# Loading the convolution constants through the sync queue, and nine fillers instead of twelve

## The chip, the cores and the metric

The kernel is one program that runs on all 8 cores of one Trainium2 chip, each core with its own eighth of the batch; the cores exchange nothing. The metric is the device time in microseconds of the slowest core. Cores 0 to 3 form one die and cores 4 to 7 the other.

## The reference

The input `x` is 64 x 8192; each of the 64 rows is split into two channels of 4096 samples. The reference turns it into 128 tokens of 64 channels (a small convolutional tokenizer), and then adds four blocks to the token matrix one after the other: an attention over feature heads, a causal attention with a mixture of 8 experts, a ReLU attention, and a second mixture of 8 experts. The part that the change touches is the first stage of the tokenizer:

```python
h = jnp.stack([emb_sample, emb_task], axis=1)                 # B, 2, 4096
h = _maxpool(jax.nn.relu(_bn(_conv1d(h, w1, b1, 1, 1), g1, be1, m1, v1)), 8)
h = _maxpool(jax.nn.relu(_bn(_conv1d(h, w2, b2, 1, 1), g2, be2, m2, v2)), 4)
h = _self_attn(h, wq, bq, wk, bk, wv, bv, gamma)
h = _bn(_conv1d(h, w3, b3, 2, 1), g3, be3, m3, v3)
```

`_bn` is `(x - m) * (g * rsqrt(v + 1e-5)) + b`, so its scale can be folded into the convolution's weights. `w1` is 16 x 2 x 3, `w2` is 64 x 16 x 3.

## The kernel before

Each core handles 8 batch rows in two streams (u = 0 and 1) of four. All weights come in packs, one DMA and one semaphore (`landed[...]`) each. The first pack, `conv`, is 128 partitions x 303 floats: the taps of the first convolution (`w1t`), and for all three batch norms the columns `g`, `v`, `cb`, `cm` and so on. The input comes as four DMAs (`QUARTERS`), each of 48 partitions x 1024 floats (three shifted copies of 16 channel rows), with one semaphore each, in the order x_in0, x_in2, x_in1, x_in3.

The engines' first work, in order:

- ScalarE issues the load of `conv` (L960) on its own queue, loads its table for the square root, and then waits for `landed["conv"]`. It takes two square roots of the variances (L965, L967).
- SyncE issues the four loads of `x` (L429), then the packs conv2, tok, const, att, moe0 and moe1 (L425), without any wait. At the end of the program it stores the output (L442).
- VectorE clears some tiles, waits for the square root, and folds the scale into the first convolution's weights: reciprocal (L1121), product with g (L1123), product with w1t into `w1s` (L1125).
- TensorE runs `WARM_UP` = 12 matmuls on a tile of zeros (the fillers, L616) as soon as that tile is cleared, then waits for `w1s` (`fold_ready`), and runs the first convolution: 8 matmuls of 512 columns (L624), each into a PSUM bank of its own. The trace shows each float32 matmul as two records. Matmul 0 waits for x_in0, 1 for x_in2, 4 for x_in1, 5 for x_in3.
- VectorE reduces each of the 8 banks by a maximum over 8 columns (L1132), in the order of the matmuls, then rectifies half of it (L1137); ScalarE rectifies the other half after four reductions (L972).
- TensorE runs ten more fillers (`WARM_ON`, L629) after the first convolution, and then the second convolution (L669), which waits for all of the reductions, the rectified halves, and `w2_ready`: GpSimd folds the scale into w2 (L480) after the pack conv2 has landed.

After that the two streams are woven: the order of each engine's work is written out by hand in `ORDER`, as digits that say whose next piece follows, and `KEEP_WARM` says how many more fillers (L656) stand between the pieces. Nothing of this changes.

Of the kernel before, what the change touches and what calls it, by code (L numbers as in the profile page):

```python
# [53 lines left out]
NCH = HALF // 512  # L54
QUARTERS = (0, 2, 1, 3)

WARM_UP, WARM_ON = 12, 10
EPS = 1e-05
EPS_RMS = 1e-06
BIG = 3e38  # L60
# [43 lines left out]
def weave(order, *streams):  # L104

    for stream in streams:
        next(stream)  # L110
    for n in order:
        next(streams[int(n)], None)
    assert all(next(stream, "done") == "done" for stream in streams)
# [34 lines left out]
def build(nc, xtaps, srcs, out):  # L148
    ctx = ExitStack()
    with ctx:  # L150
# [3 lines left out]
        def sem(name):  # L154
            return ctx.enter_context(nc.semaphore(name))
# [22 lines left out]
        W, packs = {}, {}  # L178
# [7 lines left out]
        landed = {name: sem(f"landed_{name}") for name in PACKS}  # L186
# [235 lines left out]
        @block.sync  # L422
        def _(sp):
            def load(name):
                sp.dma_start(packs[name][:, :], srcs[name]).then_inc(landed[name], 16)  # L425

            for n in QUARTERS:
                r, at = 64 * (n // 2), HALF // 4 * (n % 2)
                sp.dma_start(xs[r:r + TAPS * 2 * B, at:at + HALF // 4], xtaps[n]).then_inc(x_in[n], 16)  # L429
            for name in ("conv2", "tok", "const", "att", "moe0", "moe1"):  # L430
                load(name)

            def store(u):
                for q in range(0, HB, 2):
                    yield

                    if q < POOLED:
                        sp.wait_ge(pooled[u], q + 2)
                    else:
                        sp.wait_ge(fin_ready[u], q + 2 - POOLED)  # L440
                    first = u * HB + q // 2
                    sp.dma_start(ov[:, first:first + PR + 1:PR, :], fin[u][:, q:q + 2, :]).then_inc(out_stored, 16)  # L442

            weave(ORDER["sync"], store(0), store(1))
            sp.wait_ge(out_stored, B // 2 * 16)
# [510 lines left out]

        @block.scalar
        def _(act):

            act.dma_start(packs["conv"][:, :], srcs["conv"]).then_inc(landed["conv"], 16)  # L960
            act.wait_ge(eps_ready, 1)

            A.activation(table_in[:, :], eps[:, :], ACT.Sqrt)
# [684 lines left out]
```

## Time and profile before

| | us |
|---|---|
| time before, median of 3 runs | 159.6 (159.56 to 160.56) |
| the profiled execution, device time | 159.45 |
| span of its slowest core (core 3), first to last instruction | 157.7 |
| spans of the eight cores | 155.9 to 157.7 |
| TensorE busy in the span | 144.4 (92%) |
| VectorE busy | 116.7 (74%) |

A profile is of one execution; times in it count from the start of the span. The device time lies 1.8 us above the span. "A <- B" in a row means that B released A's wait; x12 counts instructions. A row on a queue (SPq, ACTq) is the issue of a DMA by that engine's sequencer, not its transfer.

### The profile page before, as it was taken

What the parts mean: (1) busy time and instruction counts of PE and PEld (TensorE: products, weight loads), DVE (VectorE), ACT (ScalarE), POOL (GpSimd) and SP (SyncE); (2) the same over time, 40 slices, a digit from 0 to 9 for tenths busy, and PEclk for the clock granted to TensorE, in tenths of its full rate; (3) what the DMA queues carried; (4) which work ended last, traced back from release to release, by engine and by line L of the source; (5) the groups of instructions that cost most, each with busy time, mean ns of one, the idle gap of its engine ahead of it and who ended that gap; (6) DMA issues with size and microseconds to landing.
All of it is one profiled execution on the core that took longest, in us unless ns stands there. A gap on an engine that the chain in (4) does not pass through costs nothing.

```text
span 157.7 us, 2530 instructions; the slowest of 8 cores (155.9 to 157.7 us)
## 1 busy us (share of the span) xinstructions
PE 144.4 (92%) x896; PEld 106.0 (67%) x896; DVE 116.7 (74%) x310; ACT 62.9 (40%) x141; POOL 54.1 (34%) x100
## 2 busy tenths in 40 slices
PE   6798999977699969999999999999999989999970
PEld 2233537643267726878668777899999967689970
DVE  0384467799977769854749887769889697878984
ACT  3110295632112655745175646550002222199800
POOL 4371437225188570002580000000400736503672
PEclk9999999999999999999999999999999999999997
DMA  4999940000000000000000000000000000000002
GB/s 112 184 375 325 329 165 4 0 0 2 0 4 0 2 2 0 0 0 4 0 0 0 0 2 4 0 0 4 0 0 0 4 0 0 2 0 4 0 0 67
DMA packets 2364, 6.29 MB, mean 40 GB/s; under 512 B 1264, under 2 KB 1392, under 8 KB 2096
## 3 DMA queue, kind: packets, MB, share of 16 engines
q1 hardware_dynamic: 2208, 5.98, 12.9%
q10 hardware_dynamic: 144, 0.16, 0.3%
q8 instruction: 7, 0.11, 0.3%
q14 instruction: 5, 0.04, 0.1%
HBM read 5.87 MB, written 0.26 MB: 39 GB/s over the span
## 4 chain that ended last, share of the span: by engine, by line
PE 69%; DVE 20%; DMA 3%; ACT 3%; issue 3%; DVEq 0%
PE PS L843 13%; PE PS L865 8%; PE PS L656 8%; PE PS L862 5%; PE PS L806 4%; PE PS L951 4%; DMA pack_conv<-conv 3%; PE PS L785 3%; DVE h1raw L1132 3%; PE PS L936 3%; PE PS L669 3%; PE PS L646 2%; PE PS L759 2%; PE PS L795 2%; DVE hidden L1246 2%
## 5 line engine op out<-in xcount | busy, mean ns | idle before, releaser
L656 PE MATMUL PS<-zeros 128*128 128x512 bf16 x106 | 28.5, 379 | 0.0
L843 PE MATMUL PS<-FT,w13h 128*128 128x512 f32 x44 | 17.9, 407 | 0.0
L843 PE MATMUL PS<-FT,w13l 128*128 128x512 f32 x44 | 17.2, 391 | 0.0
L1430 DVE TENSOR_TENSOR hidden<-PS,gates 128x512 f32<-128x512 f32 x22 | 14.5, 686 | 3.5 <-ACT gates L1073 3.2
L865 PEld LDWEIGHTS PS<-pack_moe,hidden 128*128 128x128 f32 x128 | 17.0, 191 | 0.0
L865 PE MATMUL PS<-pack_moe,hidden 128*128 128x64 f32 x128 | 16.9, 265 | 0.0
L587 POOL TENSOR_TENSOR rstd<-var,neg_half 128x2 f32<-128x2 f32 x4 | 2.8, 701 | 38.6 <-DVE var L1176 38.6
L1073 ACT ACTIVATE gates<-PS 128x512 f32<-128x512 f32 x22 | 12.3, 599 | 9.1 <-PE PS L843 7.9
L656 PEld LDWEIGHTS PS<-zeros 128*128 128x128 bf16 x106 | 10.2, 102 | 7.0 <-issue 1.2
L1230 DVE TENSOR_TENSOR combined<-PS,WT 128x512 f32<-128x512 f32 x16 | 11.0, 688 | 3.2 <-PE PS L865 2.4
L862 PE MATMUL PS<-pack_moe,hidden 128*128 128x192 f32 (+1 forms) x48 | 12.0, 331 | 0.0
L843 PEld LDWEIGHTS PS<-FT,w13h 128*128 128x128 f32 x44 | 8.3, 188 | 2.6 <-ACT gates L1073 0.6
L1237 DVE TENSOR_REDUCE H<-combined 128x64 f32<-128x576 f32 x8 | 9.2, 1147 | 0.2
L843 PEld LDWEIGHTS PS<-FT,w13l 128*128 128x128 f32 x44 | 8.3, 188 | 1.4
L1390 DVE TENSOR_REDUCE nmx<-PS 128x4 f32<-128x512 f32 x8 | 5.5, 689 | 5.0 <-PE PS L785 5.0
L527 POOL TENSOR_TENSOR combined<-combined 128x256 f32<-128x256 f32 (+2 forms) x12 | 5.9, 502 | 9.2 <-DVE combined L1230 8.8
L951 PEld LDWEIGHTS PS<-pack_moe,hidden 128*128 128x128 f32 x64 | 8.5, 192 | 0.3
L951 PE MATMUL PS<-pack_moe,hidden 128*128 128x128 f32 x64 | 8.4, 274 | 0.0
L785 PE MATMUL PS<-hidden,ublk 128*128 128x512 f32 x16 | 8.2, 591 | 0.0
L806 PEld LDWEIGHTS PS<-va,hidden 128*128 128x128 f32 x64 | 7.8, 192 | 0.5 <-issue 0.5
L1049 ACT ACTIVATE hidden<-hidden 128x512 f32<-128x512 f32 x8 | 5.0, 630 | 7.7 <-DVE hidden L1394 7.6
L806 PE MATMUL PS<-va,hidden 128*128 128x17 f32 x64 | 7.7, 254 | 0.0
(223 smaller groups left out, 313.1 us busy)
## 6 DMA issues: line engine op xcount, KB each, us to landing
pack_moe<-moe SPq DMA_DIRECT2D x1, 1952.0 KB, 17.8
pack_att<-att SPq DMA_DIRECT2D x1, 1034.5 KB, 12.2
xw<-xtaps SPq DMA_DIRECT2D x4, 192.0 KB, 5.7
pack_const<-const SPq DMA_DIRECT2D x1, 546.0 KB, 9.3
pack_moe<-moe SPq DMA_DIRECT2D x1, 512.0 KB, 18.5
pack_tok<-tok SPq DMA_DIRECT2D x1, 386.0 KB, 7.6
pack_conv<-conv SPq DMA_DIRECT2D x1, 384.0 KB, 6.8
out<-hidden SPq DMA_DIRECT2D x4, 64.0 KB, 1.7
```

Source lines behind the costliest of these rows:

```text
L527: c.mark(P.tensor_tensor(tmp[u][:, q, 0:n, :], tmp[u][:, q, 0:n, :], tmp[u][:, q, n:2 * n, :], ALU.add))
L656: T.matmul(bank(u, n), zeros[:, 0:128], zeros[:, :], start=True, stop=True)
L785: T.matmul(o, ublk[u][:, t // 2, t % 2, :], kblk[u][:, t // 2, :, :], start=False, stop=True)\
L806: ins = T.matmul(bank(u, 0)[:, at:at + VW], pT[s % 2][u][:, h, :], va[u][:, s, h // (NH // NKV), :], start=True, stop=True)
L843: ins = T.matmul(bank(u, k % 3), w[:, j, n, :].bitcast(F32R), FT[u][:, :, :].bitcast(F32R), start=(m == 0), stop=(m == 1))
L862: T.matmul(o[:, es[0] * C:(es[-1] + 1) * C], hh[u][:, NE + t, q * NT:(q + 1) * NT], w2r[:, t, 0:len(es) * C], start=True, stop=False)
L865: ins = T.matmul(o[:, e * C:(e + 1) * C], hh[u][:, e, q * NT:(q + 1) * NT], w2[:, e, :], start=False, stop=(e == es[-1]))
L951: ins = T.matmul(o[:, j * 128:(j + 1) * 128], gg[u][:, j, q * NT:(q + 1) * NT], gw2[:, j, :], start=False, stop=(j == NK - 1))
L1073: A.activation(sa[j % 3][u][:, :], bank(u, 2 * j % 3), ACT.Silu).then_inc(act_ready[u], 1)
L1230: V.tensor_tensor(tmp[u][:, q, 0:NE, :], o.rearrange("p (e c) -> p e c", e=NE), WT[k - 1][u][:, q, :].unsqueeze(2).broadcast_to([128, NE, ...
L1237: return V.tensor_reduce(out=dst[:, q, :], in_=tmp[u][:, q, :, :].rearrange("p e c -> p c e"), axis=AX, op=ALU.add)
L1430: V.tensor_tensor(hh[u][:, j, :], bank(u, (2 * j + 1) % 3), sa[j % 3][u][:, :], ALU.mult)\
```

## The change

The load of `conv` moves from ScalarE to SyncE, where it is issued ahead of the four loads of `x`, and `WARM_UP` goes from 12 to 9.

```diff
-WARM_UP, WARM_ON = 12, 10
+WARM_UP, WARM_ON = 9, 10
...
+            load("conv")
             for n in QUARTERS:
                 r, at = 64 * (n // 2), HALF // 4 * (n % 2)
                 sp.dma_start(xs[r:r + TAPS * 2 * B, at:at + HALF // 4], xtaps[n]).then_inc(x_in[n], 16)
...
         @block.scalar
         def _(act):
-
-            act.dma_start(packs["conv"][:, :], srcs["conv"]).then_inc(landed["conv"], 16)
             act.wait_ge(eps_ready, 1)
```

On SyncE, at the start of the program, this is the difference (`-` before, `+` changed; `pack_conv` is written for both packs, 128x303 is `conv` and 128x768 is `conv2`, and line numbers past the inserted line are one higher):

```order
 L422 UNCONDITIONAL_BRANCH
-L429 DMA xw<-xtaps 48x1024 x4
+L425 DMA pack_conv<-conv 128x303
+L430 DMA xw<-xtaps 48x1024 x4
 L425 DMA pack_conv<-conv 128x768
 L425 DMA pack_tok<-tok 128x772
```

Every load of the queue now stands one place further back. On ScalarE, before, the first rows of the program are:

```order
L957 UNCONDITIONAL_BRANCH
L960 DMA pack_conv<-conv 128x303
L963 ACT_TABLE_LOAD
L963 ACTIVATE table_in<-eps 128x1
L965 ACTIVATE sroot<-pack_conv,eps 128x80
```

and with the change:

```order
L958 UNCONDITIONAL_BRANCH
L962 ACT_TABLE_LOAD
L962 ACTIVATE table_in<-eps 128x1
L964 ACTIVATE sroot<-pack_conv,eps 128x80
L966 ACTIVATE scol<-pack_conv,eps 128x3
```

The table load is now its first instruction; the square root L965 (now L964) waits for the same pack. On TensorE, before, the program begins with

```order
L616 MATMUL PS<-zeros 128x512 x12
L624 MATMUL PS<-xw,w1s 128x512 x8
L629 MATMUL PS<-zeros 128x512 x10
L669 MATMUL PS<-h,xw 128x512 x10
L679 MATMUL PS<-hidden,pack_tok 128x256
```

and with the change:

```order
L617 MATMUL PS<-zeros 128x512 x9
L625 MATMUL PS<-xw,w1s 128x512 x8
L630 MATMUL PS<-zeros 128x512 x10
L670 MATMUL PS<-h,xw 128x512 x10
L680 MATMUL PS<-hidden,pack_tok 128x256
```

Three fillers are gone from the front, and nothing else moved.

## Rows read from the trace of the kernel before

**Rows 1.** The page: span, and granted TensorE clock in 40 slices (9: 90% or more).

```profile
span 157.7 us, 2530 instructions; the slowest of 8 cores (155.9 to 157.7 us)
PEclk9999999999999999999999999999999999999997
```

**Rows 2.** Chain that ended last, core 3, first 20 us: start us, us, what.

```profile
0.74 5.22 DMA pack_conv<-conv
...
6.87 0.30 DVE w1s L1125
7.17 0.04 issue
7.22 1.18 PE PS L624 x4
8.40 2.63 DVE h1raw L1132 x5
...
13.90 2.87 PE PS L669 x12
```

**Rows 3.** Timeline of core 3: start us, us, instruction, [idle before <- releaser].

```profile
0.74 0.41 ACTq L960 DMA_DIRECT2D pack_conv<-conv  x1
0.74 1.77 SPq L429 DMA_DIRECT2D xw<-xtaps  x4
1.19 4.86 PE L616 MATMUL PS<-zeros 128*128 128x512 bf16 x12 [1.19 <-DVE zeros L1111]
...
7.22 3.70 PE L624 MATMUL PS<-xw,w1s 48*128 48x512 f32 x16 [1.16 <-DVE w1s L1125]
8.38 4.88 DVE L1132 TENSOR_REDUCE h1raw<-PS 128x64 f32<-128x512 f32 x8 [0.75 <-PE PS L624]
9.47 1.80 POOL L480 TENSOR_TENSOR xw<-pack_conv,srowg 128x768 f32<-128x768 f32 x1 [0.72 <-DMA pack_conv<-conv]
10.86 2.33 PE L629 MATMUL PS<-zeros 128*128 128x512 bf16 x10
```

**Rows 4.** Spans and mean granted clock of the cores.

```profile
core 1: 157.4 us, clock 0.997
...
core 3: 157.7 us, clock 0.994
core 4: 157.4 us, clock 0.995
...
core 6: 157.6 us, clock 0.994
core 7: 155.9 us, clock 0.997
```

**Rows 5.** Timeline of core 7, the square root and the first reduction.

```profile
4.23 0.36 ACT L965 ACTIVATE sroot<-pack_conv,eps 128x80 f32<-128x80 f32 x1 [1.56 <-DMA pack_conv<-conv]
...
6.77 4.87 DVE L1132 TENSOR_REDUCE h1raw<-PS 128x64 f32<-128x512 f32 x8 [0.90 <-PE PS L624]
```

**Rows 6.** Timeline of core 6, the same two rows.

```profile
5.55 0.36 ACT L965 ACTIVATE sroot<-pack_conv,eps 128x80 f32<-128x80 f32 x1 [2.89 <-DMA pack_conv<-conv]
...
7.94 4.88 DVE L1132 TENSOR_REDUCE h1raw<-PS 128x64 f32<-128x512 f32 x8 [0.75 <-PE PS L624]
```

**Rows 7.** Core 3, loads of x issued at 0.74 alone, at 0.74 and 1.18, at 1.59 and 2.1.

```profile
DMA to landing us min/median/max: 4.2/4.2/4.2
DMA to landing us min/median/max: 4.2/4.8/5.4
DMA to landing us min/median/max: 6.0/6.2/6.4
```

**Rows 8.** Core 6, the four loads of x together, issue to landing.

```profile
DMA to landing us min/median/max: 4.2/5.1/5.5
```

**Rows 9.** Core 3 by windows: engines' busy times, PEclk, DMA share, GB/s.

```profile
2.00:3.00 1.00, 1.00 (x4) 0.43 (x3) 0.00 (x0) 0.66 (x2) 0.13 (x4) 1.00 0.96 168
3.00:4.00 1.00, 1.00 (x4) 0.33 (x3) 0.00 (x0) 0.00 (x0) 0.00 (x0) 1.00 0.94 287
```

**Rows 10.** Timeline, the twelve fillers on core 1 and on core 5.

```profile
1.19 5.29 PE L616 MATMUL PS<-zeros 128*128 128x512 bf16 x12 [1.19 <-DVE zeros L1111]
...
1.19 4.11 PE L616 MATMUL PS<-zeros 128*128 128x512 bf16 x12 [1.19 <-DVE zeros L1111]
```

## Prediction

> **What bounds the kernel now.** I read the page first: the slowest core has a span of 157.7 us [rows 1]. Then the chain that ended last, because a change at the very front can only count if the chain begins there. It does [rows 2]: from 0.74 us it is the load of the convolution constants for 5.22 us, until 5.96; then the square root and the folding, with w1s begun at 6.87; the first convolution from 7.22; the eight reductions from 8.38 [rows 3]; the second convolution at 13.90. From the landing to the first reduction it is 8.38 - 5.96 = 2.42 us, of which 1.26 lie ahead of the first matmul and 1.16 behind its start. The twelve fillers run from 1.19 for 4.86 us, to 6.05, and TensorE then stands idle for 1.16 us [rows 3]: on core 3 they hide nothing.
>
> Next I compared cores, since they run one program and differ mostly in when this load lands. Core 7 has it at 4.23 and reduces from 6.77, core 6 at 5.55 and from 7.94, core 3 at 5.96 and from 8.38 [rows 2, 3, 5, 6]. Their spans are 155.9, 157.6 and 157.7 [rows 4]. What lies behind the first reduction is 149.1, 149.7 and 149.3 us: the same within 0.6, while the starts differ by 1.6. So a microsecond won ahead of the reductions is carried to the end almost whole; nothing later in the program takes it back. That is the strongest reading here, and the sum rests on it.
>
> **The change, part by part.**
>
> *The load of conv.* Before, it is issued at 0.74 on ScalarE's queue, at the same moment as the first load of x on SyncE's [rows 3]. The first load of x, though larger (48 x 4096 bytes, 192 KB, against 151.5), lands after 4.2 us, at 4.98 [rows 7]; conv after 5.22. Now conv has the place of the first load, is issued at the same 0.74 (one issue takes 0.41), and nothing stands beside it until the next issue, 0.4 later. What it will take there no row shows. Upper bound: 5.22, as now. Nearest row: the first load in that place, 4.2, that is 1.0 less on core 3. On core 6 the same comparison is 5.55 against 0.74 + 4.2 = 4.98 [rows 6, 8], 0.6 less. And conv is 40 KB smaller, which at the 168 to 287 GB/s moved in this stretch [rows 9] is 0.15 to 0.25 us less again. I take 0.2. So 1.2 on core 3, 0.8 on core 6. Lower bound: core 7's 3.5 us from issue to landing (4.23 - 0.74) [rows 5], less the time of the 192 KB that no longer share the engines, 0.7 to 1.1 us at the rates above, so a landing at 3.1 at the least. That far it would not be felt, as the next two paragraphs show; what ends the gain is x and, at 5.06, the fillers: 5.06 + 1.16 = 6.2 for the first reduction is 2.2 us less than now, and nothing can give more.
>
> The Trainium skill (DMA: Bandwidth & Descriptors, Queues, rings and completion order) says that a DMA engine takes turns between the queues that have work for it. By that rule conv now shares each engine with x's queue and after the change does not, which would give the same order of gain as the rows; the trace agrees in that two loads issued together, the smaller one on its own queue, landed 1.0 apart.
>
> *The loads of x.* They stand one issue further back: 0.41 to 0.44 us each. Is there slack? Matmul 0 needs x_in0. It lands at 4.98 now and its matmul starts at 7.22; moved by 0.44, or even to where conv lands today (5.96, when both are in), it is there when w1s is ready at about 4.76 + 1.26 = 6.0. Matmul 1 needs x_in2, issued at 1.18 and landed after 5.4, at 6.58 [rows 7]. Its reduction is due 0.6 (4.88 / 8) after the first one, and starts no sooner than 6.58 + 1.16 = 7.74. That is as if the first had started at 7.14. So on core 3 this wait is the next one: 8.38 - 7.14 = 1.24 us can be won if x_in2 does not move, 0.8 if it moves by its issue. The bytes ahead of it are the same as before (both loads), so I expect little movement: I take 0.2, a gain of 1.0. x_in3, after 6.4 us from 2.1, lands at 8.5: matmul 5 at 8.5 gives a reduction at 9.7, five places (3.0) behind a first one at 6.7, earlier than 7.14, so it does not bind.
>
> *The later packs.* Each is issued 0.44 later. The nearest need is conv2: GpSimd's folding starts at 9.47, just released by that load, and ends at 11.27, 2.6 us ahead of the second convolution at 13.90 [rows 2, 3]. With that at 12.9 and the folding at most 0.44 later (11.7) there are 1.2 us left. Cost nothing. ScalarE loses an issue of 0.41 ahead of its table load, which ends long before the pack lands. Nothing.
>
> *The fillers.* Twelve take 4.86 us on core 3 and 5.29 on core 1, about 0.43 each, which for 512 columns is the 1.2 GHz level; the ten after the first convolution take 2.33, or 0.23 each, the 2.4 GHz level [rows 3, 10]. (The granted clock reads full in both [rows 1, 9]; it is the pace that tells.) Nine at the slow pace end at 1.19 + 9 x 0.43 = 5.06. They must end before w1s is ready, at about 6.0 on core 3 and at 4.7 on core 7 if its landing of 4.23 also comes 0.8 earlier. There they would delay 0.4 on a core whose span is 1.8 below the slowest [rows 4]. Twelve would end at 6.05 to 6.48 and, with conv landing early, bind: taking three away keeps 0 to 0.5 us that the first part would otherwise lose on the slower cores.
>
> *The sum.* Spans expected: core 3, 157.7 - 1.0 = 156.7; core 6, 157.6 - 0.8 = 156.8; cores 1 and 4 stand at 157.4 and gain alike [rows 4]. The slowest is then 156.8, which is 0.9 below 157.7. The profiled execution was 159.45, 0.15 under the median of 159.6; against its own time 158.55, against the median **158.7 us**, 0.6% less.
>
> **The rivals.**
>
> *A. TensorE's clock is not up when the first convolution starts.* For: the work ahead of it is a quarter shorter, and with twelve fillers the rise came early on core 5 (4.11 us for all twelve) and not at all within core 1's (5.29) [rows 10]. Against: the idle time behind the fillers shrinks too, 6.0 - 5.06 = 0.9 us against 1.16, through which core 3's clock stayed up; and core 5's was up after some seven fillers (7 x 0.43 + 5 x 0.22 = 4.1). The price: a matmul of the first convolution takes 3.70 / 8 = 0.46 now, and twice that, 0.9, at the slow level, slower than the 0.6 of a reduction. If the rise only comes 5 us into the convolution (as long as core 1's fillers stayed slow), five matmuls are slow; then TensorE ends its eight at 6.0 + 5 + 1.4 = 12.4, the ten fillers end at 14.7, and the second convolution starts 0.8 later than the 13.90 of now: 160.4. If it does not rise before those fillers either, 7.2 + 4.3 us put it at 17.5, 3.6 later: 163.2. It decides once TensorE's last filler ends after 13.90, that is once more than four of the eight matmuls are slow (6.0 + 12 x 0.46 + 2.33 = 13.9), and a single core of eight is enough, since the slowest is what counts. This is the case on the other side. If only the first matmul is slow, 0.4 of the gain goes: 159.1, within the likeliest case's range.
>
> The Trainium skill (TensorE: Matmul & The Clock Gate, Part 1) says that the moment of the rise depends on the chip's own phase and not on a count of matmuls, so that the same kernel shows different counts. The trace agrees: cores 1 and 5 differ by 1.2 us over the same twelve. It makes this rival a chance for each core, not a fixed step.
>
> *B. The loads of x become the wait.* If x_in2 is held back by conv's whole transfer, 0.5 to 0.9 us by [rows 9], instead of 0.2, the first reduction is in effect at 7.14 + 0.9 = 8.04, and the gain on core 3 is 0.3: 159.3. For: DMA is near full use, 0.94 to 0.96, from 2 us on [rows 9]. Against: conv's bytes ran ahead of x_in2 already.
>
> *C. The move does nothing for the landing.* The Trainium skill (DMA: Bandwidth & Descriptors, Issuing engines are not separate DMA queues) says that DMAs issued by different engines run on the same 16 DMA engines, and that issuing on several saves only the sequencer's time. As a mechanism of this kernel: conv still waits on the same full engines and lands at 5.96, only x is issued 0.4 later, in its slack of over 2 us for x_in0 and 0.6 for x_in2, and the fillers go from idle time. Then 159.5. Against it stands the 1.0 us between two loads that were issued together [rows 2, 7].
>
> **How the numbers follow.** Likeliest, a gain of 0.5 to 1.5 us: 68%, own range 158.1 to 159.1. B, 12%: 159.1 to 159.4. C, 8%: 159.4 to 159.7. A, 7%: 159.8 to 163.2. A gain above 1.5, where conv lands at the low bound and x_in2 earlier as well (core 3's reductions then from 6.6): 5%, 157.8 to 158.1. The range 157.9 to 160.0 leaves out little of the last, and most of A's dear half; it also takes in that the three runs of before are spread over 1 us. A measurement of this kernel tells about 1% from no change, that is 158.0 to 161.2. Faster by over that needs 1.6 us: 10%. Slower by over it needs A at its dear end: 4%. Within: 86%.
>
> **What would show it.** In the changed kernel's profile of core 3: the square root starts at 4.6 to 5.0 and not 5.98; the fillers end near 5.06; the first matmul starts near 6.0 and the first reduction near 7.2; the first reductions have at most 0.3 of idle time between them, ended by x_in2's matmul; the second convolution starts near 12.9; and span less first reduction is still 149.1 to 149.7 on every core. Matmuls of the first convolution 0.9 apart would be A; a first reduction early with a gap of over 0.5 behind it B; a square root at 5.9 C. The forecast as a whole is wrong if what lies behind the first reduction grows.

## The result, and the profile after

| us | before | changed |
|---|---|---|
| median of 4 runs each, alternating | 159.58 (159.28 to 160.56) | 162.75 (162.69 to 162.82) |
| the profiled execution, device time | 159.45 | 162.69 |
| span of its slowest core | 157.7 (core 3) | 160.9 (core 4) |

The changed kernel is slower in this comparison: ratio 1.0188, 95% interval 1.0144 to 1.0232. The forecast of 158.7 us, range 157.9 to 160.0, is missed on the wrong side. (Every ratio here and further on leaves out executions over 1.5% above their kernel's fastest and those in which one die is over 1% longer at a lower granted clock, as happens now and then whatever the kernel; a slow core of the kind told of here can by itself put an execution there, and so I count cores beside the ratios.)

The page of the changed kernel, against [rows 1] (PEld is the loading of weights):

```profile
span 160.9 us, 2524 instructions; the slowest of 8 cores (155.6 to 160.9 us)
PE 149.5 (93%) x893; PEld 108.8 (68%) x893; DVE 116.5 (72%) x310; ACT 62.8 (39%) x141; POOL 53.8 (33%) x100
PEclk9999999999999999999999999999999999999998
```

VectorE's busy time has not moved (116.5 against 116.7); TensorE is busy for 5 us more although it has three matmuls fewer. So its matmuls got slower, and yet the granted clock reads full in every slice. The spans of the cores, against [rows 4]:

```profile
core 0: 156.9 us, clock 0.998
core 1: 155.7 us, clock 1.000
core 2: 160.8 us, clock 0.997
core 3: 155.8 us, clock 1.000
core 4: 160.9 us, clock 0.997
core 5: 155.6 us, clock 0.997
core 6: 155.9 us, clock 1.000
core 7: 155.9 us, clock 1.000
```

This is the row to see. Before, the cores lay between 155.9 and 157.7. Now six lie between 155.6 and 156.9, and two, one on each die, at 160.8 and 160.9, with nothing between. Core 3, the slowest before, has gained 1.9. In the other three executions of this comparison the slow cores were core 0, core 0 again, and core 6, at 160.9 to 161.0: one core each time, and not always the same. (In the second of these, cores 6 and 7 stood at 157.8 and 157.9 too.)

The timeline of core 3, a core that gained, against [rows 3]:

```profile
0.74 0.39 SPq L425 DMA_DIRECT2D pack_conv<-conv  x1
1.19 4.02 PE L617 MATMUL PS<-zeros 128*128 128x512 bf16 x9 [1.19 <-DVE zeros L1110]
...
3.53 0.36 ACT L964 ACTIVATE sroot<-pack_conv,eps 128x80 f32<-128x80 f32 x1 [1.30 <-DMA pack_conv<-conv]
...
5.14 4.57 PE L625 MATMUL PS<-xw,w1s 48*128 48x512 f32 x16
6.01 0.29 PEld L625 LDWEIGHTS PS<-xw,w1s 48*128 48x128 f32 x3 [0.37 <-DMA xw<-xtaps]
...
6.70 4.87 DVE L1131 TENSOR_REDUCE h1raw<-PS 128x64 f32<-128x512 f32 x8 [1.52 <-PE PS L625]
...
9.64 2.33 PE L630 MATMUL PS<-zeros 128*128 128x512 bf16 x10
...
12.22 4.56 PE L670 MATMUL PS<-h,xw 64*128 64x512 f32 x20 [0.25 <-DVE h L1136]
```

(L670 is the second convolution.) And the timeline of core 4, which ran the same program beside it:

```profile
1.19 4.02 PE L617 MATMUL PS<-zeros 128*128 128x512 bf16 x9 [1.19 <-DVE zeros L1110]
...
3.50 0.36 ACT L964 ACTIVATE sroot<-pack_conv,eps 128x80 f32<-128x80 f32 x1 [1.28 <-DMA pack_conv<-conv]
...
5.14 8.43 PE L625 MATMUL PS<-xw,w1s 48*128 48x512 f32 x16
...
7.25 0.69 DVE L1131 TENSOR_REDUCE h1raw<-PS 128x64 f32<-128x512 f32 x1 [2.10 <-PE PS L625]
...
13.50 3.86 PE L630 MATMUL PS<-zeros 128*128 128x512 bf16 x10
...
17.30 4.56 PE L670 MATMUL PS<-h,xw 64*128 64x512 f32 x20
```

The two are alike up to 5.14 us: the constants land at the same time, the nine fillers take the same 4.02 (0.43 each, the 1.2 GHz level). Then core 3 does its first convolution in 4.57 and core 4 in 8.43. That the clock is not up when the nine fillers end is the rule here and not the exception: seven of the eight cores took the full 4.02. Five of these have the full pace from the second matmul of the convolution on; the two slow ones, 2 and 4, do not. The view of line L625 gives the duration of one record (two of which make a float32 matmul, and they overlap) on each, core 4 first, then core 3:

```profile
L625 PE MATMUL PS<-xw,w1s x16: 1054/1057/1217, 5.1 to 12.5; 48*128 48x512 f32 x16
```

```profile
L625 PE MATMUL PS<-xw,w1s x16: 589/589/1093, 5.1 to 9.1; 48*128 48x512 f32 x16
```

Minimum, median and maximum in ns. Core 4's matmuls are slow to the last one, and even its next fillers take 3.86 for ten, against 2.33: 0.43 each at first. The clock was at the 1.2 GHz level until far into them, that is from the first filler at 1.2 us to about 16 us, while TensorE had hardly a pause (0.4 us behind the first matmul). The chain of waits of core 4 shows that this sets the end:

```profile
1.19 4.02 PE PS L617 x9
5.21 8.36 PE PS L625 x16
13.57 3.80 PE PS L630 x10
17.37 2.83 PE PS L670 x12
```

No reduction stands in it; in [rows 2] and on core 3 the reductions do. So the 3.2 us between the two slowest cores (core 4 now, core 3 before) come apart as follows. The first reduction starts at 7.25 instead of 8.38: 1.1 gained. From there to the second convolution it is 17.30 - 7.25 = 10.05 instead of 13.90 - 8.38 = 5.52: 4.5 lost. Behind that both have the same 143.6 to 143.8 us. Rounded, 4.5 - 1.1 - 0.2 = 3.2.

### The profile page after: what moved, and what is told of

Read it like the earlier page. It is cut to its first block, busy times and chain, and to the rows that moved or that the text cites. A ratio compares the mean times of both kernels' runs of the same rounds, so it can differ in the third digit from the quotient of the medians.

```text
span 160.9 us, 2524 instructions; the slowest of 8 cores (155.6 to 160.9 us)
## 1 busy us (share of the span) xinstructions
PE 149.5 (93%) x893; PEld 108.8 (68%) x893; DVE 116.5 (72%) x310; ACT 62.8 (39%) x141; POOL 53.8 (33%) x100
## 4 chain that ended last, share of the span: by engine, by line
PE 77%; DVE 16%; ACT 3%; issue 2%; DVEq 0%
PE PS L844 13%; PE PS L866 8%; PE PS L657 7%; PE PS L625 5%; PE PS L863 5%; PE PS L807 4%; PE PS L952 4%; PE PS L786 3%; PE PS L617 2%; PE PS L937 2%; PE PS L670 2%; PE PS L630 2%; PE PS L647 2%; PE PS L760 2%; PE PS L796 2%
## 5 line engine op out<-in xcount | busy, mean ns | idle before, releaser
L625 PE MATMUL PS<-xw,w1s 48*128 48x512 f32 x16 | 8.4, 1076 | 0.0
L1131 DVE TENSOR_REDUCE h1raw<-PS 128x64 f32<-128x512 f32 x8 | 5.2, 687 | 3.9 <-PE PS L625 3.9
```

What stands on the lines that cost most here:

```text
L625: T.matmul(PS[:, column(n), :], w1s[r, :], xs[r, at * 512:(at + 1) * 512], start=True, stop=True)\
```

## The experiments

My theory after the result: the load's move does what it should, and nine fillers are too short a stretch, so that the rise of the clock falls into the convolution, and on a core now and then it does not come there either. Rivals: the move itself does it (the convolution now starts at 5.1, into earlier loads of x), or both only together; later, that the number of fillers counts and not their length, or that the gaps in the convolution where it waits for x keep the clock down. All runs start from the changed kernel. The chips differ, so each kernel is compared with the kernel before on its own chip, and cores are called late when their span is 157.3 or more at a granted clock of at least 0.985, and dear at 160 or more. A late core is a sign of a low clock only where the work starts early. In the kernel before, whose load lands late, 27 of 144 cores on the fourth chip below pass the mark as well, at up to 157.7; none there is dear.

**The load moved alone.**

```diff
-WARM_UP, WARM_ON = 9, 10
+WARM_UP, WARM_ON = 12, 10
```

> The load of conv moved as in the changed kernel, but twelve fillers. Theory 1 (three fillers fewer is what leaves single cores at the 1.2 GHz level through the first convolution): no core stays low, every core's convolution begins where the fillers end, 5.3 to 6.3 us, and all spans are 155.5 to 157.0; the time is 158.0 to 158.8, 0.6% below before. Theory 2 (the early start of the convolution, with a wait for x between its matmuls, leaves them low): one or two cores at 160 or more again, time 162 to 163.

160.78 us against 160.94, ratio 0.9995 (0.9963 to 1.0027); no dear core. This is not known to be the chip of the first comparison, where the kernel before took 159.58, and the changed kernel itself was not run beside the four of this group. The twelve fillers now hold the convolution back, on core 4:

```profile
1.19 5.30 PE L617 MATMUL PS<-zeros 128*128 128x512 bf16 x12 [1.19 <-DVE zeros L1110]
...
6.42 3.70 PE L625 MATMUL PS<-xw,w1s 48*128 48x512 f32 x16
```

The move alone neither costs nor shows its gain on this chip. In the profiled execution cores 0 to 3 had a granted clock of 0.983 to 0.987 and spans of 157.3 to 158.1; the four others lay at 156.2 to 156.7.

**Nine fillers alone, the load where it was.**

```diff
-            load("conv")
...
+            act.dma_start(packs["conv"][:, :], srcs["conv"]).then_inc(landed["conv"], 16)
```

> The load of conv stays on ScalarE's queue; only the fillers go from twelve to nine. The idle time between the ninth filler (5.05) and the first matmul of the convolution (7.2 on a core with a late load) grows from 1.2 to 2.2 us. Theory 1: single cores stay at 1.2 GHz through the convolution, at least as often as in the changed kernel, and since they also start later, the slowest span is 161 to 163 and the time 162.5 to 164.5. Theory 2: the clock is up as before and the time is that of before, 159.5.

162.24 us against 160.94, ratio 1.0089 (1.0057 to 1.0121): slower, with the slowest core at 159.5 to 161.6 in every execution. Core 0 and core 5 of the profiled one:

```profile
6.67 7.19 PE L624 MATMUL PS<-xw,w1s 48*128 48x512 f32 x16 [1.46 <-DVE w1s L1125]
...
13.79 2.33 PE L629 MATMUL PS<-zeros 128*128 128x512 bf16 x10
```

```profile
1.19 3.55 PE L616 MATMUL PS<-zeros 128*128 128x512 bf16 x9 [1.19 <-DVE zeros L1111]
...
6.57 5.40 PE L624 MATMUL PS<-xw,w1s 48*128 48x512 f32 x16 [1.83 <-DVE w1s L1125]
```

Nine fillers in place of twelve harm without the move. Core 0 has not come up: its matmuls stay 0.85 apart to the end of the convolution. Core 5 had (its fillers took 3.55, not 4.02), then idled for 1.83 us, and its matmuls go from 0.43 apart to 0.85 apart at the third: the clock fell back. So where the load stays, fewer fillers can cost in two ways, by a shorter stretch and by a longer pause behind it, and this run doesn't weigh the one against the other. In the changed kernel there is no such pause; there the runs with nine and eleven fillers side by side, below, are the ones that tell.

**Ten fillers; three more inside the convolution.**

```diff
-WARM_UP, WARM_ON = 9, 10
+WARM_UP, WARM_ON = 10, 10
```

> The load moved, ten fillers: they end at 5.5. Theory 1: a core left low becomes rarer; I expect some executions with a core near 161 and some without, so a median anywhere from 158 to 162.7 and runs that differ by 3 us or more. Theory 2: as with nine, 162.7 in every execution.

160.31 us, ratio 0.9969 (0.9936 to 1.0002), and no dear core by the mark above. Ten are not safe all the same: in the profiled execution, at 162.04, core 4 stood at 160.3 with a granted clock of 0.982 and took 6.77 us for its convolution:

```profile
5.57 6.77 PE L625 MATMUL PS<-xw,w1s 48*128 48x512 f32 x16
```

The next run puts three fillers behind the first matmul of the convolution.

```diff
+                if n == 0:
+                    for _ in range(3):
+                        T.matmul(PS[:, NCH - 1, :], zeros[:, 0:128], zeros[:, :], start=True, stop=True)
```

> The load moved; nine fillers ahead and three more behind the convolution's first matmul, where the trace of the changed kernel shows TensorE waiting for the second load of x. The same number of fillers as before, ended at about 7.3 at the slow pace (5.05 + 0.9 + 1.3). Theory 1 in its simple form (the number of fillers ahead of the bulk of the convolution counts): no low core, and since the second matmul starts at up to 7.3 on a core whose clock rises late, spans 156 to 157.5, time 158.3 to 159.3. If it is instead the unbroken stretch of fillers from the start that counts, broken here by 0.9 us of a convolution matmul, low cores remain and the time is 162 to 163.

163.38 us, ratio 1.0158 (1.0085 to 1.0231), with a core at 161.4 to 161.6 in three of four executions. The three fillers put there do not cure it. The profiled execution is the one left over, with granted clocks of 0.75 to 0.85 and 189.25 us, so why they don't is not seen.

**The changed kernel again, on a second chip, with fourteen, eleven and no fillers beside it.** The kernel before took 159.19 us here (158.66 to 159.72).

> The changed kernel, unaltered, beside the kernels below on one chip. Theory 1 (nine fillers leave single cores at the 1.2 GHz level through the first convolution, by chance for each core and run): one to three cores with a span some 5 us above the others' and 161 or more in nearly every execution, time 162.5 to 163.5, since a chance of even one in six per core leaves only a quarter of the runs free. Theory 2 (something of the first chip): 160 or less here.

159.41 us, ratio 0.9994 (0.9963 to 1.0025), where 1.0188 stood: level with the kernel before. The mechanism is there, its dear form is not. Of ten executions three had no late core and took 158.06 to 158.35; seven had one to four at 157.5 to 158.9, and took 159.31 or more. Core 5 of the profiled execution:

```profile
5.14 6.53 PE L625 MATMUL PS<-xw,w1s 48*128 48x512 f32 x16
...
11.60 2.33 PE L630 MATMUL PS<-zeros 128*128 128x512 bf16 x10
```

There the clock came up within the convolution: the ten fillers behind it have the full pace. Its span is 157.5, the others' 155.7 to 156.1.

```diff
-WARM_UP, WARM_ON = 9, 10
+WARM_UP, WARM_ON = 14, 10
```

> The load moved, fourteen fillers: they end at 7.15 on a core that stays at 1.2 GHz throughout them, at 5.3 to 6.7 on others. Theory 1: no low core; the first reduction is at 6.8 to 8.3 us, set by the fillers' end and not by the load, so that what the move won is spent on fillers: the time is that of the kernel before, within 0.3%. A theory in which more fillers are always better has it under twelve's.

159.51 us, ratio 1.0035 (1.0009 to 1.006): no dear core, but the fillers end as late as 7.17 and first reductions start at up to 8.33. Fourteen cost what the load gained.

```diff
-WARM_UP, WARM_ON = 9, 10
+WARM_UP, WARM_ON = 11, 10
```

> The load moved, eleven fillers: they end at 6.0 at the latest. Theory 1: the chance of a low core falls from nine (every run) over ten (one run in ten) to none; the convolution begins 0.4 earlier than with twelve on cores whose clock rises late. Time 0.3% below the kernel before, equal to ten's median but without its slow runs.

158.75 us, ratio 0.997 (0.9959 to 0.9982). Six of seven executions took 158.62 to 158.93 with no core above 157.1. The seventh, 162.55, had core 1 at 160.8 with a granted clock of 0.979, while the other cores of its die read 1.0. The cores that stayed low at the start read 0.997, so this may be another event; there is no trace of it. Core 0 of the profiled execution:

```profile
1.19 4.88 PE L617 MATMUL PS<-zeros 128*128 128x512 bf16 x11 [1.19 <-DVE zeros L1110]
...
6.00 4.27 PE L625 MATMUL PS<-xw,w1s 48*128 48x512 f32 x16
...
7.73 4.88 DVE L1131 TENSOR_REDUCE h1raw<-PS 128x64 f32<-128x512 f32 x8 [2.93 <-PE PS L625]
```

Two more fillers cost 0.86 us of the start, and six of seven executions have no late core: the fastest of the three versions timed on this chip, though its interval (0.9959 to 0.9982) and that of nine fillers (0.9963 to 1.0025) overlap.

```diff
-WARM_UP, WARM_ON = 9, 10
+WARM_UP, WARM_ON = 0, 10
```

> The load moved, no fillers ahead of the convolution. It then starts when w1s and x are in, 4.6 to 5.2 us. If TensorE's clock rises by any matmul work, the convolution's eight matmuls (0.85 us each at 1.2 GHz) bring it up within 3 to 5 us as the fillers do, by 8 to 10 us, and the last ones are 0.43 apart on most cores. If the convolution's own matmuls (48 rows of float32) do not lift it, and only fillers do, all eight cores run the whole convolution at 0.85 each, until 11.8 or later, and the clock rises only within or behind the ten fillers that follow: spans 159.5 to 161.5 on every core.

163.51 us in its one execution, every core's span between 157.6 and 161.7. Cores 3 and 5:

```profile
4.67 7.13 PE L625 MATMUL PS<-xw,w1s 48*128 48x512 f32 x16 [4.67 <-DVE w1s L1124]
...
11.74 2.33 PE L630 MATMUL PS<-zeros 128*128 128x512 bf16 x10
```

```profile
4.55 8.73 PE L625 MATMUL PS<-xw,w1s 48*128 48x512 f32 x16 [4.55 <-DVE w1s L1124]
...
13.22 4.45 PE L630 MATMUL PS<-zeros 128*128 128x512 bf16 x10
```

Six cores, like core 3, came up while they did the convolution, two, like core 5, only in the fillers behind it. So neither of the two ideas written down above stands whole: the convolution's matmuls can raise it, and can fail to for 8.7 us.

**A third chip: the same again, and what the fillers do elsewhere.** Before took 160.44 us (159.8 to 163.28); cores 4 to 7 had a granted clock of about 0.98.

> The changed kernel again, on whatever chip this is, beside the three below. On the first chip a core was left low until the fillers behind the convolution in every execution and had a span of 161 (time 162.7); on the chip of the second batch low cores came up within the convolution, with spans of 157.5 to 158.0 (time 159.4), and 3 of 10 executions had none (158.1 to 158.4). If that is chance from core to core and run to run, this one gives a mixture of both. If it is a property of the chip, its executions agree among themselves.

159.64 us, ratio 0.9978 (0.9949 to 1.0008). Nine executions had no core above 159.2; the tenth took 164.31 with core 6 at 162.5 and a granted clock of 0.985, like the other cores of its die, which were at 157.2 to 157.5.

> The load moved, eleven fillers, a second time. The first time it was 0.3% under the kernel before with no low core in six of seven executions. Theory 1 (the length of the first row of fillers decides): again no span above 157.2 on cores whose granted clock stays at 0.99 or more, time 0.2 to 0.5% under the kernel before. If the changed kernel beside it has cores at 161 here and this one has none, the two fillers decide.

159.66 us, ratio 0.9957 (0.9939 to 0.9974): eleven fillers are again ahead of the kernel before, and no core with a clock of 0.99 or more is above 157.2, where the changed kernel beside it has two, at 157.6 and 157.8. In time they are level with it (159.64), the intervals overlap, and in both the slowest cores are mostly those at 0.98.

```diff
+                if n < NCH - 2:
+                    T.matmul(PS[:, NCH - 1, :], zeros[:, 0:128], zeros[:, :], start=True, stop=True)
```

> The changed kernel with one more filler behind each of the convolution's first six matmuls. On a core whose clock is up, matmul and filler take 0.43 + 0.22 = 0.65 against 0.6 for a reduction, so 0.3 us are lost over six. Theory 1a (it is the convolution's own matmuls, float32 on 48 rows, that do not bring the clock up, and fillers do): a low core comes up during the convolution, its matmuls 1.28 apart until then; no core is left low until 13 us or later, and no span reaches 161, at most 159. If TensorE's work in the convolution were as good as a filler's, the fillers between change nothing and low cores of 161 appear as often as in the changed kernel beside it.

171.59 us, ratio 1.0719 (1.0686 to 1.0752), far above every expectation. None of its six executions meets the terms above, so the ratio is rough, but its cores with a granted clock of 0.99 or more lie at 160.0 to 169.6 too. Core 0 of the profiled execution, the fastest at 166.26:

```profile
5.02 1.12 PE L625 MATMUL PS<-xw,w1s 48*128 48x512 f32 x2
6.07 0.39 PE L628 MATMUL PS<-zeros 128*128 128x512 bf16 x1
...
6.39 1.12 PE L625 MATMUL PS<-xw,w1s 48*128 48x512 f32 x2
...
7.45 0.39 PE L628 MATMUL PS<-zeros 128*128 128x512 bf16 x1
```

One matmul and one filler are 1.37 us apart from the next pair, where 0.43 + 0.22 = 0.65 was expected. So fillers can't be mixed in among these matmuls for nothing. In this execution all eight cores have this pace by the second pair, so none was left low at the start; but that is one execution, and it can't tell whether the fillers between did it. On cores 2, 5 and 6 the pace fell back later, at 10 to 11 us. Core 2 from 10 to 15 us (busy times, with TensorE's first, granted clock, DMA share, GB/s):

```profile
10.00:15.00 5.00, 5.00 (x8) 1.10 (x7) 1.70 (x3) 0.51 (x1) 1.75 (x5) 0.62 1.03 328
```

TensorE was occupied throughout, and the granted clock still went down to a mean of 0.62. Why is open.

```diff
-WARM_UP, WARM_ON = 9, 10
+WARM_UP, WARM_ON = 9, 3
```

> The changed kernel with three fillers behind the convolution instead of ten. In the changed kernel's profile the low core lost its time in two places: eight matmuls at 0.85 instead of 0.43 (last reduction at 13.5 instead of 10.9) and ten fillers at 0.43 instead of 0.22, which put the second convolution at 17.2, 2.2 behind what the reductions would allow. With three, a low core would start its second convolution at about 14.8. If its clock then rises as soon, its span is 158.5 to 159, 2.3 us less than 161; if the second convolution runs at the low level too (12 matmuls, 0.43 more each), up to 5 us come back and the span is 161 or more. Cores whose clock is up: the engine idles up to 1.6 us ahead of the second convolution and the span is 155.8 as before.

160.72 us, ratio 1.0034 (1.0014 to 1.0053), 1.1 us above the changed kernel beside it. The run was to show what a dear core gets back with seven fillers fewer behind the convolution; no core was dear in its ten executions, so that stays open. What the fewer fillers did is open a pause: core 6, its timeline and then the stretch from 10 to 15 us (busy times, granted clock, DMA share, GB/s):

```profile
9.77 0.82 PE L630 MATMUL PS<-zeros 128*128 128x512 bf16 x3
...
12.09 6.26 PE L670 MATMUL PS<-h,xw 64*128 64x512 f32 x20 [1.50 <-DVE h L1136]
```

```profile
10.00:15.00 5.00, 3.50 (x11) 1.65 (x11) 1.77 (x4) 0.00 (x0) 1.93 (x5) 0.75 1.05 328
```

TensorE idled for 1.50 us, and the second convolution then took 6.26 for its first 20 records instead of 4.56. The same happened on core 1, after 1.75 us; the six others idled for 0.96 to 1.86 us and kept their clock. So the ten fillers are not waste: without seven of them two of eight cores lost the clock over the reductions.

**A fourth chip: length against number, and the gaps.** Before took 159.26 us (158.95 to 159.54).

> The changed kernel on a further chip, or on one seen before. So far a core left at 1.2 GHz cost it 5 us in four of four executions on the first chip, 1.5 to 3 us in most executions of the second batch and 5 us in one of ten of the third. If the share of dear cores is a property of the chip, its ten executions here agree: 162.5 or more in at least eight, or in at most one. If it is chance for each execution, a number in between.

159.73 us, ratio 1.0004 (0.9966 to 1.0041) without the two of nine executions that had a core at 160.8 and took 162.58 and 162.60. Two had no late core: 158.17 and 158.14.

```diff
-            for n in range(WARM_UP):
-                T.matmul(PS[:, NCH - 1, :], zeros[:, 0:128], zeros[:, :], start=True, stop=True)
+            for n in range(12):
+                T.matmul(PS[:, NCH - 1, 0:384], zeros[:, 0:128], zeros[:, 0:384], start=True, stop=True)
```

> The changed kernel with its nine fillers of 512 columns replaced by twelve of 384: the same number of columns (4608), twelve matmuls as before, the same 3.85 us at 1.2 GHz, ended at 5.05. If what counts is how long TensorE works on fillers before the convolution, nothing changes: low cores as often as in the changed kernel beside it, time within 0.3% of it. If it is the number of matmuls, it behaves as the load moved with twelve fillers: no low core.

159.57 us, ratio 1.0002 (0.9974 to 1.003). Twelve fillers of 384 columns last as long as nine of 512 (12 x 384 = 9 x 512; both 4.02 us in the profiles), and give 12 late cores in 80, one at 161.2; the changed kernel beside it had 13 in 72. So it is the length of the stretch, not the number. The Trainium skill (TensorE: Matmul & The Clock Gate, Part 1) says that the rise is a matter of time and not of a count of matmuls. These two runs agree with that.

```diff
+            pe.wait_ge(x_in[2], 16)
```

> The changed kernel, but the convolution's first matmul waits for the second load of x too: TensorE idles from 5.05 to about 6.0 instead of working on one matmul and waiting behind it. If any work of the convolution helps to bring the clock up, idling in its place leaves more cores low than in the changed kernel beside it: two or more per execution, median 0.5 to 2 us over it. If the convolution's first matmul is of no help, the rate is the same, and the first reduction is at 7.2 instead of 6.2 to 6.9, which costs at most 0.5 us because the second matmul waited for that load in any case.

161.31 us, ratio 1.0126 (1.0102 to 1.015). The first matmul waits here for the second load of x too, so that the convolution has no gap, and a pause stands ahead of it. Three executions took 160.98 to 161.37, and 10 of their 24 cores were late; the fourth took 180.34, with granted clocks down to 0.82. Core 2:

```profile
6.79 6.97 PE L626 MATMUL PS<-xw,w1s 48*128 48x512 f32 x16 [1.57 <-issue]
```

Core 2 stayed at the low level through the convolution without a gap in it, so the gap isn't needed for a miss. That more cores miss here can be put down to the pause as well, which came in with the edit.

## Why the prediction was wrong, point by point

**The step that failed is the clock: the sum put three fillers fewer at no cost to it, and rival A, which held the cost, got too small a chance.** The case was named, with its mechanism, its place and its price, and given 7% (its dear end 4%). Its second price assumed that the rise does not come before the fillers behind the convolution: a second convolution at 17.5, and 163.2 us. Measured: 17.30, and 162.75. The start of the convolution in that price was 0.9 us too late (6.0 against 5.14) and its length 1.2 too short (7.2 against 8.4), so a part of the closeness is luck. What made the chance small were two arguments "against". The first was that the idle time behind the fillers shrinks too, from 1.16 to 0.9. That asks whether a clock that is up stays up; the question was whether it had come up at all. [Rows 3, 10] held the answer: core 1's twelve fillers took 5.29 us, all of them at about 0.43, and core 3's 4.86, of which nine at 0.43 are 3.9 and the last three 1.0, so that its rise came behind the ninth too. With nine the rise falls into the convolution on most cores, and there two of eight missed it, to about 16 us. The second was that core 5 was up after seven. But that is one core of eight, and the text itself said that a single one decides. If one core in twelve stays down, eight cores have a late one in half of all executions (1 - (11/12)^8 = 0.5). The counted share in the changed kernel was 13 of 72 on the fourth chip, which makes 0.8 of all executions; seven of nine had one.

**"Taking three away keeps 0 to 0.5 us" had the wrong sign.** It looked at what fillers delay, not at what they buy. Twelve do bind once the load is early (the move alone: 0.9995), and eleven bind too, at 6.00; their median is still 0.7 us under that of nine on the second chip (158.75 against 159.41), where none of the ten executions with nine had a dear core, and equal to it on the third (159.66 and 159.64).

**The load of the constants: right in direction, too small.** The square root on core 3 starts at 3.53 and not at 4.6 to 5.0: the landing moved by 2.4 and not by 1.2, within the bounds given (3.1 to 5.96). The nearest row, a load of x in that place beside the load of `conv`, was a row of two transfers side by side; `conv` alone takes 2.8 us from its issue. The Trainium skill (DMA: Bandwidth & Descriptors, Queues, rings and completion order) says that a DMA engine takes turns between the queues that have work for it. By that rule a load that no longer shares gains just so, and the trace agrees; that nothing else differs between the two queues is not shown. Rival C is out.

**The loads of x: no wait of note on core 3, but one on core 0.** On core 3 the second one releases its matmul at 6.01, 0.6 earlier than the 6.58 of before, not 0.2 later. On core 0 of the same execution rival B did happen:

```profile
7.17 3.70 PE L625 MATMUL PS<-xw,w1s 48*128 48x512 f32 x14 [0.49 <-DMA xw<-xtaps]
8.33 4.28 DVE L1131 TENSOR_REDUCE h1raw<-PS 128x64 f32<-128x512 f32 x7 [0.92 <-PE PS L625]
```

The first reduction is early there (6.71), the other seven wait 0.92 us for that load, and the second convolution starts at 13.25 where it was 12.80 before; the span is 156.9 instead of 156.5. So the 0.2 that the sum took for this term fits neither core; core 0 did not set the time. On core 3, what now ends the gain is the fillers: they end at 5.21 (5.06 forecast), 0.5 after w1s is ready (4.43 + 0.29 = 4.72).

**The rule that a won microsecond is carried through** holds where the reductions bound the stage: core 3, 155.8 - 6.70 = 149.1, as before. On core 4 it is 160.9 - 7.25 = 153.7. That what lies behind the first reduction could grow was named as what would overturn the forecast, and it did, since TensorE at half its clock (8.36 for eight matmuls) is slower than the reductions (4.87).

**The sum came near the time of the executions without a miss, in part by luck.** Without a late core the changed kernel takes 158.06 to 158.35 on the second and fourth chip (five of nineteen executions), where the median of before is 159.2 and its fastest 158.66: 0.8 to 1.1 less than the median, against 0.9 forecast. An execution has that gain only if the clock of all eight cores comes up early. But core by core the gain was mis-sized: core 3 won 1.9 and not 1.0, core 6 1.7 and not 0.8, and what sets these executions is a core at 156.3 to 156.5, whichever it is.

**Still open:** why a dear core came in each of four executions of the first comparison, and in none of ten, one of ten and two of nine on the second, third and fourth chip, where the changed kernel was level with the kernel before. Whether it is a property of the first chip or chance was not settled; four more kernels with nine fillers' worth of time ahead (the load unmoved, three between, the short ones, held for x) had late cores too, each on the one chip it ran on. Open too is why the same eight matmuls bring the clock up on one core and not on the next.

## What to carry to other kernels

Fillers ahead of the first real matmuls are not idle cover: count what they buy, on the core whose clock rises last, before taking any away, and remember that with eight cores a rare miss on one is a common miss of the kernel. Where an early load lets the work start sooner, keep the stretch ahead of it long enough and accept a small wait: the load moved and eleven fillers gave 0.997 and 0.9957 on two chips, while nine gave 0.9994 and 0.9978 on the same two and 1.0004 and 1.0188 elsewhere. That is a gain of 0.3 to 0.4% over the kernel before, and over nine fillers mainly one of fewer misses. And read the pace of the instructions and the span of each core before a mean: here a page of full clock hid a core at half of it.

## What the runs showed of the hardware that was not expected

- The granted clock reads 1.00 while the pace is that of the 1.2 GHz level at the start of the kernel; later, in the kernel with three fillers behind the convolution, the same column read 0.75 over 5 us with such a stretch in them. In these traces it can't be used for the first microseconds.
- Core 4 stayed at the low level from 1.2 to about 16 us with TensorE occupied nearly all the time, by nine fillers, eight float32 matmuls of 48 rows, and most of ten fillers.
- A pause of 1.5 us (three fillers, core 6) or 1.83 us (load unmoved, core 5) was enough for the clock to be down soon after, on some cores and not on others (with three fillers, core 2 kept it over 1.86 us). On cores 2, 5 and 6 of the kernel with a filler between the matmuls it fell with no pause at all.
- A float32 matmul and a bf16 filler in turn took 1.37 us a pair, at the full clock, against 0.43 and 0.23 for each among its own kind. What it is that costs the 0.7 us is open.
